# The first feed-forward of a two-layer decoder kernel, rebuilt as a per-tile pipeline

## The reference, cut to the part that changes

Six sublayers follow each other, each normalises x and adds its result to it. The change acts on the first feed-forward (tokens 1024, D = 512, F = 2048) and on the shared output step of two attentions, in which the feed-forward weights are rounded to three values for later use.

## Time and profile before

| | |
|---|---|
| time, median of 3 runs | 1501.13 us (1497.11 to 1505.40) |
| profiled execution | 1495.03 us, span 1493.3 us |
| TensorE matmul busy | 1251.2 us, 84% |
| VectorE busy | 975.9 us, 65% |
| ScalarE busy | 684.9 us, 46% |
| GpSimd busy | 452.0 us, 30% |
| mean granted TensorE clock | 0.899 |

### The profile page before, as it was taken

How to read it: one execution, slowest core, us unless ns; L and a number is a source line. 1 busy time by engine, 2 the same in 40 slices (tenths; PEclk the granted TensorE clock), 3 DMA queues, 4 the chain that set the end, 5 groups by cost and what they waited for, 6 DMA issues and landing times. The chain is left out here.

```text
span 1493.3 us, 17164 instructions
## 1 busy us (share of the span) xinstructions
PE 1251.2 (84%) x6258; PEld 933.0 (62%) x6274; DVE 975.9 (65%) x1567; ACT 684.9 (46%) x1198; POOL 452.0 (30%) x348
## 2 busy tenths in 40 slices
PE   5999997899989776999763075999699999798799
PEld 4566663788857664788531042678578887476555
DVE  6777775799964545347659997358665536555456
ACT  3455554688853324402255442722255514544163
POOL 1565564777710012040045672100045510000000
PEclk9999999899999997977877588968799988899899
DMA  5333330324331611010050001000111110235301
GB/s 169 117 129 104 132 129 17 82 66 125 79 127 52 216 49 58 0 36 1 3 202 0 0 1 56 1 29 2 50 43 50 29 43 1 96 127 186 113 1 57
DMA packets 64051, 103.69 MB, mean 69 GB/s; under 512 B 22400, under 2 KB 43232, under 8 KB 58848
## 3 DMA queue, kind: packets, MB, share of 16 engines
q1 hardware_dynamic: 63968, 102.59, 20.8%
HBM read 92.07 MB, written 10.50 MB: 69 GB/s over the span
## 5 line engine op out<-in xcount | busy, mean ns | idle before, releaser
L583 POOL TENSOR_TENSOR roped<-roped,turned 128x512 f32<-128x512 f32 x96 | 125.8, 1325 | 99.0 <-DVE turned L549 99.0
L256 PE MATMUL PS<-ident,HN 128*128 128x128 f32 x192 | 39.2, 348 | 69.8 <-DVE HN L201 49.6
L1796 PE MATMUL PS<-ident,BIG 128*128 128x128 f32 x256 | 36.5, 304 | 72.9 <-DVE BIG L241 71.7
L1796 PEld LDWEIGHTS PS<-ident,BIG 128*128 128x128 f32 x256 | 32.7, 157 | 78.8 <-issue 55.9
L256 PEld LDWEIGHTS PS<-ident,HN 128*128 128x128 f32 x192 | 29.0, 178 | 84.7 <-DVE HN L201 43.2
L1212 POOL MEMSET BIG<- 128x4096 f32 x8 | 28.4, 3589 | 165.8 <-POOLq L860 132.3
L549 DVE TENSOR_TENSOR roped<-PS,rope_q_sb 128x512 f32<-128x512 f32 x96 | 65.6, 684 | 18.2 <-ACT turned L489 12.6
L1783 PE MATMUL PS<-f_w,f_xq 128*128 128x512 bf16 x248 | 62.1, 405 | 10.0 <-ACT f_xq L267 9.0
L1874 ACT ACTIVATE f_hq<-PS,negm 128x512 bf16<-128x512 f32 x64 | 39.6, 689 | 64.9 <-PE PS L1796 64.9
L819 DVE TENSOR_REDUCE nmax<-PS 128x1 f32<-128x257 f32 x128 | 54.4, 425 | 21.3 <-PE PS L719 20.5
L1884 POOL TENSOR_TENSOR BIG<-BIG,f_b 128x2048 f32<-128x2048 f32 x8 | 37.6, 4728 | 99.5 <-DMA f_beta<-in_beta 98.6
(11 more groups left out here) (279 smaller groups left out, 3736.8 us busy)
## 6 DMA issues: line engine op xcount, KB each, us to landing
raw<-in_ffw SPq DMA_DIRECT2D x16, 1024.0 KB, 4.9
xo_raw<-in_ffw SPq DMA_DIRECT2D x8, 1024.0 KB, 6.0
f_w<-ternary SPq DMA_DIRECT2D x4, 2048.0 KB, 10.8
wa_out_raw<-in_ffw SPq DMA_DIRECT2D x8, 1024.0 KB, 5.7
wa_raw<-in_wqk SPq DMA_DIRECT2D x20, 256.0 KB, 2.7
wq_raw<-in_wq SPq DMA_DIRECT2D x16, 256.0 KB, 2.7
kv<-in_ctx SPq DMA_DIRECT2D x32, 128.0 KB, 2.7
kt<-in_ctx SPq DMA_DIRECT2D x64, 64.0 KB, 2.5
```

The lines of the kernel that those rows point to most:

```text
L256: last = pe.transpose(PS[:, banks[t % 2], c * P:(c + 1) * P], HN[:, t % 2, c * P:(c + 1) * P], ident[:, :])
L583: added = pool.tensor_tensor(roped[:, h % 2, m, cols], roped[:, h % 2, m, cols], turned[:, m, cols], ALU.add)
L1796: last = pe.transpose(PS[:, f, c * P:(c + 1) * P], hid[:, t, k * P:(k + 1) * P], ident[:, :])
```

```diff
-                def in_turn(head, part, piece):
+                def in_turn(head, part, piece, lag):
...
                     for n in range(H // 4, 2 * NT):
                         part(n)
-                        if n - H // 4 < PIECES:
-                            piece(n - H // 4)
+                        if 0 <= n - H // 4 - lag < PIECES:
+                            piece(n - H // 4 - lag)
...
-                        if h == RING + 3:
-                            load(0)
-                            load(1)
+                    load(0)
+                    load(1)
...
-                    in_turn(head, part_high, piece)
+                    in_turn(head, part_high, piece, 1)
...
-                    in_turn(head, part_low_, piece)
+                    in_turn(head, part_low_, piece, 0)
...
+        def feed_forward_normed(name, use, first):
...
+                @block.sync
+                def _(sp):
+                    sp.wait_ge(cleared, 1)
+                    for r in range(0, BR, 32):
+                        sp.dma_start(W[r:r + 1, 0, :], dram["b1"][0:1, :]).then_inc(brow_in, 16)
+                    for w, w_in, i in ((w1, w1_in, first), (w2, w2_in, first + 1)):
...
+                        sp.dma_start(flat, ternary[i].rearrange("n p k -> p n k")).then_inc(w_in, 16)
+                        if i == first:
+                            sp.dma_start(b2[:, :], dram["b2"]).then_inc(b_in, 16)
+                            sp.dma_start(gamma[:, :], dram["gamma"]).then_inc(b_in, 16)
+                            sp.dma_start(beta[:, :], dram["beta"]).then_inc(b_in, 16)
+                    sp.wait_ge(cleared, 2)
+                    for t in range(NT):
+                        sp.wait_ge(q_ready, t + 1)
+                        sp.dma_start(qcols[t:t + 1, :].rearrange("o p -> p o"), qinv[:, t:t + 1]).then_inc(q_out, 16)
+                        sp.wait_ge(q_out, 16 * (t + 1))
+                        if t >= 2:
+                            sp.wait_ge(qrow_low, t - 1)
+                        for r in range(0, BR, 32):
+                            sp.dma_start(qraw[r:r + 1, t % 2, :], qcols[t:t + 1, :]).then_inc(q_in[t % 2], 16)
...
+                @block.gpsimd
...
+                    pool.wait_ge(b_in, 48)
+                    for t in range(3):
+                        bias(t)
+                    for t in range(NT):
+                        pool.wait_ge(var_done, t + 1)
+                        pool.tensor_tensor(hr0[:, t:t + 1], hve[:, t:t + 1], mhalf[:, :], ALU.pow
+                                           ).then_inc(pow_done, 1)
+                        if t + 3 < NT:
+                            bias(t + 3)
...
+                    def up(t):
...
+                                pe.matmul(out_, qrow[:, t % 2, :], brow[:, at:at + 512], start=True, stop=False)
+                                for d in range(DC):
+                                    last = pe.matmul(out_, xq[:, d, t * P:(t + 1) * P], w1[:, d, at:at + 512],
+                                                     start=False, stop=(d == DC - 1))
...
+                    for t in range(NT + 1):
+                        if t + 2 < NT:
+                            turn_input(t + 2)
+                        if t + 1 < NT:
+                            up(t + 1)
+                        if t:
+                            turn(t - 1)
+                            down(t - 1)
...
+                    def gelu(t):
+                        for j in range(2):
+                            act.wait_ge(up_done, 2 * t + j + 1)
+                            act.activation(hid[:, t, j * FH:(j + 1) * FH], up_bank(j), ACT.Gelu,
+                                           scale=xdeq[:, t:t + 1], accum_out=hsum[:, t, j:j + 1]
+                                           ).then_inc(gelu_done, 1)
...
+                    for t in range(NT + 1):
+                        if t < NT:
+                            gelu(t)
+                        if t:
+                            quantise(t - 1)
+                        if t < NT:
+                            square(t)
+                        if t + 2 < NT:
+                            copy_input(t + 2)
+                        if t + 3 < NT:
+                            norm(t + 3)
+                        if t:
+                            copy_hidden(t - 1)
+                        if t + 2 < NT:
+                            row_high(t + 2)
...
+                    for t in range(NT + 1):
+                        if t < NT:
+                            centre(t)
+                        if t + 2 < NT:
+                            scales(t + 2)
+                        if t >= 2:
+                            residual(t - 2)
+                        if t < NT:
+                            shift(t)
+                        if t + 2 < NT:
+                            row_low(t + 2)
...
-            lambda: feed_forward("f0", 2, 0, True, ACT.Gelu, False),
+            lambda: feed_forward_normed("f0", 2, 0),
```

More of the change, by code:

```diff
@@ L1697, in wide_attention, with ln_roots @@
                             wo, o_in, lambda h: dram["wo1"][:, h, :], 2)
+        def ln_roots(dve, use):
+            c = Chain(dve, ln_dve, ln_count[0])
+            dve.wait_ge(ln_stat, NT * (use + 1))
+            for t in range(NT):
+                c.step(dve.bn_aggr(meanvar[:, t, :], stats[:, t, :]))
+            c.join()
+            dve.tensor_scalar(veps[:, :], meanvar[:, :, 1], EPS, None, ALU.add).then_inc(ln_var, 1)
+            dve.wait_ge(ln_std, use + 1)
+            c.step(dve.reciprocal(rr[:, :], sd[:, :]))
+            c.join()
+            c.step(dve.tensor_tensor(rt[:, :], rr[:, :], rr[:, :], ALU.mult))
+            c.join()
+            c.step(dve.tensor_tensor(rt[:, :], rt[:, :], veps[:, :], ALU.mult))
+            c.join()
+            c.step(dve.tensor_scalar(rt[:, :], rt[:, :], -0.5, 1.5, ALU.mult, ALU.add))
+            c.join()
+            c.step(dve.tensor_tensor(rstd[:, :], rr[:, :], rt[:, :], ALU.mult))
+            c.join()
+            return c
@@ new lines, in feed_forward_normed, with up_bank, _, bias @@
+        def feed_forward_normed(name, use, first):
+            stack = ExitStack()
+            with stack:
+                w1 = sb(name + "_w1", [P, DC, F], BF16, stack=stack)
+                w2 = sb(name + "_w2", [P, FC, D], BF16, stack=stack)
+                xq = sb(name + "_xq", [P, DC, TOK], BF16, stack=stack)
+                hq = sb(name + "_hq", [P, 2, FC, P], BF16, stack=stack)
+                gamma = sb(name + "_gamma", [P, F], stack=stack)
+                beta = sb(name + "_beta", [P, F], stack=stack)
+                b2 = sb(name + "_b2", [P, D], stack=stack)
+                W = sb(name + "_W", [P, 2, F], stack=stack)
+                junk = sb(name + "_junk", [P, F], BF16, stack=stack)
+                BR = 96
+                brow = sb(name + "_brow", [BR, F], F32R, stack=stack)
+                qraw = sb(name + "_qraw", [BR, 2, P], stack=stack)
+                qrow = sb(name + "_qrow", [BR, 2, P], F32R, stack=stack)
+                nbias = sb(name + "_nbias", [P, NT], stack=stack)
+                qinv = sb(name + "_qinv", [P, NT], stack=stack)
+                hsum = sb(name + "_hsum", [P, NT, 2], stack=stack)
+                negmu = sb(name + "_negmu", [P, NT], stack=stack)
+                hsq = sb(name + "_hsq", [P, NT], stack=stack)
+                hve = sb(name + "_hve", [P, NT], stack=stack)
+                hr0 = sb(name + "_hr0", [P, NT], stack=stack)
+                hr1 = sb(name + "_hr1", [P, NT], stack=stack)
+                hsig = sb(name + "_hsig", [P, NT], stack=stack)
+                hrstd = sb(name + "_hrstd", [P, NT], stack=stack)
+                hmax = sb(name + "_hmax", [P, NT], stack=stack)
+                hinv = sb(name + "_hinv", [P, NT], stack=stack)
+                hscale = sb(name + "_hscale", [P, NT], stack=stack)
+                deq2 = sb(name + "_deq2", [P, NT], stack=stack)
+                mhalf = sb(name + "_mhalf", [P, 1], stack=stack)
+                posm = sb(name + "_posm", [P, 1], stack=stack)
+                hid = BIG[:, :].rearrange("p (t f) -> p t f", t=NT)
+                braw = W[0:BR, 0, :]
+                qcols = nc.dram_tensor(name + "_qcols", (NT, P), F32, kind="Internal").ap()
+                w1_in, w2_in = sem(name + "_w1_in"), sem(name + "_w2_in")
+                b_in, brow_in = sem(name + "_b_in"), sem(name + "_brow_in")
+                cleared = sem(name + "_cleared")
+                brow_high, brow_done = sem(name + "_brow_high"), sem(name + "_brow_done")
+                nbias_done = sem(name + "_nbias")
+                xn_done = sem(name + "_xn")
+                q_ready = sem(name + "_q_ready")
+                q_out = sem(name + "_q_out")
+                q_in = (sem(name + "_q_in0"), sem(name + "_q_in1"))
+                qrow_high, qrow_low = sem(name + "_qrow_high"), sem(name + "_qrow_low")
+                step_done = sem(name + "_step")
```

(248 more changed lines are left out.)

## The result

The kernel after took 1459.64 us (median of 4 runs, 1457.92 to 1466.39) beside 1499.49 us before: ratio 0.9743, 95% interval 0.9702 to 0.9785, some 39 us less. The profiled execution took 1458.15 us, span 1456.1 us.

The account below looks back on a forecast made before the run. No single engine bounds the old feed-forward; in the new one a 16.5 us cycle per tile sets the pace. Saving 12 us there and 12 in the wide outputs takes 24 off 1501: 1477 us, range 1453 to 1498.

Parts of the forecast that it names:

- both terms of the sum: Whole kernel: some 12 us saved in the first feed-forward plus 12 in the wide outputs, 24 us off 1501.
- The wide outputs, put at 12 us: Both wide outputs: rounding a block later breaks the chain behind TensorE's waits of 10.4 and 13.0 us; 12 us gained.
- the first wait of each, put at 6: Start of each wide output: TensorE's first wait for a low part stays, some 6 us in all.
- The feed-forward, put at 12 us saved: First feed-forward as a chain per tile: last statistics at about 909 us instead of 921.4, some 12 us saved.
- The start: First feed-forward: start gets later as TensorE waits for the inverse scale; first gelu's end at about 779 us.
- two small transfers: Feed-forward start: inverse scale's trip to DRAM and back, counted with twenty first products after beta lands at 767.7 us.
- The seven tiles to the last gelu: Feed-forward after the first gelu: one tile at 13 us, five at 16.5, one at 14.
- what follows, to the last statistics: Feed-forward's end after the last gelu: 11 us of VectorE and a 10 us tail.
- This ring sets the pace: Feed-forward tile: centring to gelus takes 15.6 us, 16.5 with handovers, against VectorE's 13.5, so this cycle limits.
- The other side,: Feed-forward: waiting TensorE falls to lower clock, tile nears 22 us, total near 1512 us; slower given 0.08.

## Why the prediction was right, and where it was wrong

The forecast was 1477 us, 24 less than before: 12 from the new feed-forward, 12 from the wide outputs. Measured were 1459.6 us, 39 to 40 less. Direction and range hold; both terms of the sum were mis-sized. That the total fell inside the range is partly luck: what the feed-forward did not give, the wide outputs gave more than twice over.

**Main cause.** ScalarE's rounding of the weight pieces a block later, with the later load of the first two pieces, makes the whole gain. With these edits alone the kernel took 1454.7 us, 42.3 less; with the new feed-forward alone 1498.8 us, a ratio of 1.0003 (0.9983 to 1.0023). Of the 42.3 us the late rounding gives 27.3 (1469.6 us with it alone), and the move of the loads 15.0 on top; the move alone was not run.

**The wide outputs, put at 12 us.** The mechanism was as forecast: each operand of the products is kept as a high part, made by ScalarE, and a low part, made from it by VectorE, and ScalarE's conversion of a weight piece held up the next high part, and so the low part that TensorE waits for. The step that failed is the size. I took TensorE's waits for low parts in the two outputs, 10.4 and 13.0 us, less the first wait of each, put at 6, and then cut the 17 that remained to 12 with nothing to show for the cut. With the rounding late, 18.0 us of those waits are gone (10.4 to 0, and 13.0 to 5.4); the first output had no such first wait, and the second's, 5.4 us, stays. And waiting is not the whole price: TensorE's own busy time in these stretches fell by 3.6 us (91.22 to 87.61) and 3.7 us (95.55 to 91.82), with the granted clock at 1.00 for 0.98 and at 0.95 for 0.93. That makes 25.3 of the 27.3 us. In the first output the clock is about half of the 3.6, by an estimate: it fell once, behind the seventh wait, and from 530.7 to 534.4 us products followed each other every 0.43 us where they otherwise do every 0.23, which cost some 1.6 us.

The length of the loop gives the size as well, as an estimate. Each block of 24 products waited for one turn of work between ScalarE and VectorE, 6.7 and 7.9 us in turn, while TensorE needs 5.45; over eight blocks in each of two outputs that is 2 × 8 × (7.3 - 5.45), about 30 us.

**The move of the loads, not in the sum.** Where they are issued between the output weights, the two 1 MB pieces delay six weights behind them. With the late rounding alone TensorE waited 6.6 us for one; from the first product with these weights to the first block it took 22.6 us, and 13.9 with the loads moved; the second output's products took some 94 us, and 90 with the loads moved. Such a wait stood in the trace of the kernel before, 4.7 us ahead of the products that read `wo`; I left it out:

```profile
444.00 7.86 PE L937 MATMUL PS<-wo,wv 128*128 128x512 f32 x12 [4.69 <-DMA wo<-in_wo]
```

**The feed-forward, put at 12 us saved.** This failed: its stage, from the first aggregate of statistics to the next sublayer's first load, took 177.5 us before and 179.8 after. The forecast added up the start, the tiles and the rest to the last statistics. Its end, counted from the start of the stage, is 14 us too early, in three terms. The start was put at 33.6 us and took 41.8: I had priced the scale's write and return at two small transfers, but the write alone takes some 7 us even with nothing else on the queue (median 7.4), and the first one, behind the weights, gamma and beta, took 18.2 until the read could be issued. With the first scales sent ahead of those loads the first gelu came 12.1 us sooner, and the stage shrank by 9.9. The seven tiles to the last gelu were put at 109.5 us and took 112.5, and what follows, to the last statistics, was put at 21 and took 23.9.

In a stretch of the kernel after with two such writes, of 128 elements each, and six short reads (765 to 800 us) the trace has 294 packets under 512 bytes. The Trainium skill says under "DMA: Bandwidth & Descriptors", section "Rules for kernel authors", that a non-contiguous last dimension becomes one descriptor per element. The trace agrees: two writes alone are 256 elements.

For this write of 0.5 KB the trace has 7.4 us. The Trainium skill, under "DMA: Bandwidth & Descriptors", section "Latency and other measured facts", puts the fixed cost of a DMA at about 2 us. The measurement decides; no run here shows how much of the difference the 128 elements make.

**"This ring sets the pace".** The step: a tile's centring, quantising, transposes, products, copies and gelus, one after the other, were put at 16.5 us and taken as the only limit. A tile took 17, but the reason was half of it. A second path, VectorE's quantising, the scale's 10.4 us trip through DRAM, row copy and gelu, is as long. With the products put ahead of the next input's transposes, which cuts the first path, tiles still took 17.1 to 17.7 us and the kernel 1461.3 us. With the row copied a tile later as well, steady tiles took 14.4 us and the stage 170.7.

**The other side,** TensorE falling to its lower clock for a tile of 22 us, did not come, though its mechanism is there: after TensorE had idled 4.1 us, twenty products took 6.2 us at a granted clock of 0.72 (803.05 to 809.24), and 4.6 us at 1.00 where they followed other work (866.20 to 870.84). The granted clock over the tiles was 0.84.

Still open: whether the new feed-forward costs a little. The whole change (0.9743) stands slightly above the wide outputs alone (0.9708), with overlapping intervals, and in the traces the stage took 177.5 to 177.6 us in the three kernels with the old feed-forward, and 179.8 and 183.6 in the two with the new one. Open too is what both mends of the new feed-forward, the later row and the scales ahead of the loads, give together; that was not run.

## What to carry to other kernels

When two engines that each take their instructions in the program's order hand work to each other, write out the loop (the ring) of steps that wait for one another, next to the work that it feeds: here one 2.0 us conversion issued a step too early made a ring of 7.3 us beside 5.45 us of products, and moving it behind the next hand-over gave 27 us. Look also at what a bulk load stands ahead of on its queue: two 1 MB loads moved behind six of 256 KB gave 15 us, and two tiny round trips put ahead of 4 MB shortened the stage by some 10. The pipeline with fewer passes won nothing here, because its new dependences, a trip through DRAM among them, were as long as the work that they replaced; and where two rings were about equal, cutting one showed nothing (17 us per tile before and after, 14.4 with both cut).

## What the runs showed of the hardware

Writing one column of 128 four-byte values to DRAM took 7.4 us from issue to landing (median of eight, 6.8 to 18.2), longer than 1 MB took elsewhere in the same trace (4.8 us for one). From the issue of the read until a waiting engine could use the row it took 2.9 us more in that trace, and 3.3 to 3.9 in the run with the products first. The trace of the kernel after lists the transfers with their size and time to landing:

```profile
sa_wo_raw<-in_wo0a SPq DMA_DIRECT2D x1, 1024.0 KB, 4.8
...
f_qcols<-f_qinv SPq DMA_DIRECT2D x8, 0.5 KB, 7.4
```

Seven waits of 0.8 to 2.2 us between blocks of TensorE's products came with more than their own 10.4 us: the same 384 products were busy 3.6 us longer, and behind the seventh wait the granted clock fell (0.72 over 529 to 535 us) and came back, though no wait in that output was longer than 2.2 us.
